# A decoder layer's pipelined loop: an iteration reordered on TensorE, VectorE and ScalarE, and one copy moved from VectorE to ScalarE

**Trace summary.** How to read it: one execution, slowest core, us unless ns; L and a number is a source line. 1 busy time by engine, 2 the same in 40 slices (tenths; PEclk the granted TensorE clock), 3 DMA queues, 4 the chain that set the end, 5 groups by cost and what they waited for, 6 DMA issues and landing times. The chain is left out here.

```text
span 577.3 us, 15312 instructions
## 1 busy us (share of the span) xinstructions
PE 490.5 (85%) x4995; PEld 377.9 (65%) x4996; DVE 352.1 (61%) x1276; ACT 247.5 (43%) x700; POOL 271.9 (47%) x270
## 2 busy tenths in 40 slices
PE   0557879999999999999979668999999999999920
PEld 0436657777777777777857555777777777777710
DVE  2765898888988889888896862333333333333325
ACT  2224435665556655556544412343433434343400
POOL 1322125644456444464445351646666665666630
PEclk9997999999999999999988969999999999999975
DMA  7620221223312223122244123778777666666669
GB/s 227 194 97 7 66 68 58 88 77 96 105 58 89 84 90 105 59 88 87 86 140 141 40 79 79 127 142 154 132 119 115 111 109 102 110 107 110 90 140 335
DMA packets 56779, 62.22 MB, mean 108 GB/s; under 512 B 7664, under 2 KB 51088, under 8 KB 56720
## 3 DMA queue, kind: packets, MB, share of 16 engines
q1 hardware_dynamic: 39984, 39.95, 23.4%
q0 software_dynamic: 14448, 19.31, 20.4%
q10 hardware_dynamic: 2288, 2.18, 1.2%
HBM read 33.18 MB, written 28.23 MB: 106 GB/s over the span
## 5 line engine op out<-in xcount | busy, mean ns | idle before, releaser
L1639 PE MATMUL scores<-up_s,xn1T 128*128 x316 | 106.6, 460 | 0.7 <-ACT xn1T L742 0.7
L529 POOL DMA_INDIRECT acc<-yspace,xspace x40 | 62.5, 1562 | 50.8 <-DVE yspace L1224 33.5
L1648 PE MATMUL scores<-down_s,xn2T 88*128 x316 | 82.2, 382 | 0.6 <-ACT xn2T L750 0.6
L1219 DVE TENSOR_TENSOR xn<-xn,scores 128x176 f32<-128x176 f32 x79 | 26.6, 337 | 89.6 <-ACT xn L746 89.6
L529 POOL DMA_INDIRECT acc<-yspace,probT x39 | 60.7, 1557 | 37.9 <-DVE yspace L1224 21.6
L491 POOL TENSOR_TENSOR kr<-kr,ks 128x256 f32<-128x256 f32 x16 | 11.6, 723 | 114.6 <-DVE ks L1122 114.6
L1639 PEld LDWEIGHTS scores<-up_s,xn1T 128*128 128x128 f32 x316 | 53.7, 190 | 17.7 <-issue 0.9
L1648 PEld LDWEIGHTS scores<-down_s,xn2T 88*128 88x128 f32 x316 | 53.7, 190 | 6.2 <-issue 0.8
L750 ACT ACTIVATE xn2T<-scores 88x256 f32<-88x256 f32 x79 | 29.9, 379 | 56.8 <-PE scores L1655 56.8
L746 ACT ACTIVATE xn<-scores 128x176 f32<-128x176 f32 x79 | 25.0, 317 | 64.7 <-PE scores L1639 64.7
L1342 PE MATMUL scores<-xn3T_all,sup_s 128*128 128x128 f32 x360 | 48.4, 288 | 2.7 <-POOL xn3T_all L461 2.7
(11 more groups left out here) (234 smaller groups left out, 1041.9 us busy)
## 6 DMA issues: line engine op xcount, KB each, us to landing
up_s<-in_upw SPq DMA_DIRECT2D x16, 352.0 KB
xspace<-routed SPq DMA_DIRECT2D x40, 136.5 KB
probT<-routed SPq DMA_DIRECT2D x39, 136.5 KB, 2.5
acc<-zeros SPq DMA_DIRECT2D x34, 128.0 KB, 3.0
down_s<-in_downw SPq DMA_DIRECT2D x16, 176.0 KB
routed<-pad SPq DMA_DIRECT2D x17, 136.5 KB, 3.2
xn3T_all<-acc SPq DMA_DIRECT2D x4, 512.0 KB, 6.4
out<-xres SPq DMA_DIRECT2D x4, 512.0 KB, 4.2
```

The costliest lines, as they stand in the source:

```text
L529: pool.indirect_dma_start(acc[k % 2], bass.IndirectOffsetOnAxis(ap=xg[k][:, D:D + 1].bitcast(I32), axis=0), y[k], None, compute_op=ALU.add ...
L1219: dve.tensor_tensor(act_, sil, SB[0][:, INTER:2 * INTER], op=ALU.mult).then_inc(S["a_done"], 1)
L1639: last = pe.matmul(SB[0][:, 0:2 * INTER], xgT[:, h * P:h * P + P], up_s[:, bass.ds(e, 1), h, :].rearrange("p a n -> p (a n)"), start=h == ...
L1648: last = pe.matmul(SB[1 + 2 * (k % 2)][:, 0:D], aT[:, h, :], down_s[:, bass.ds(e, 1), h, :].rearrange("p a n -> p (a n)"), start=h == 0, s ...
```

**Timings so far.**

| what | value |
|---|---|
| median of 3 runs | 578.97 us (578.97 to 580.36) |
| profiled execution: time, span | 579.09 us, 577.3 us |
| one iteration of the first loop, each of three in a row around 176 to 230 us | 17.95 us |
| busy in one of these iterations: PE, DVE, ACT, POOL | 16.85, 15.70, 10.41, 8.90 us |
| granted TensorE clock in these iterations | 1.00 |
| 300 to 577 us, mostly the second loop: PE, DVE busy | 238.86, 108.64 of 277 us |

**Task.**

```python
x = x + _L0_attn_ref(_layernorm(x), Wq, Wk, Wv, ...)           # first norm
x = x + _L0_xattn_ref(_layernorm(x), ctx, pos, ctx_pos, ...)   # second norm
x = x + _L0_ffn_ref(_layernorm(x), gate_w, experts, shared)    # third norm

# cross-attention
q, k = apply_axial_rope(x @ Wq, pos), apply_axial_rope(k, ctx_pos)
w = softmax(einsum('bqhd,bkhd->bhqk', q, k) * scale)
out = einsum('bhqk,bkhd->bqhd', w, v) @ Wout + bout
# feed-forward
cw = _combine_weights(xt, gate_w)     # softmax, best 2 groups, best 4 experts in them
out = sum_e cw[:, e] * (swiglu(xt @ up[e].T) @ down[e].T)
out = out + swiglu(xt @ shared_up.T) @ shared_down.T
```

**Change tried.**

- DVE: in iterations from n = 3 on, the steps of the best groups, the rotation of the queries and the weighted sum (`turned_sum`, `sum_reciprocal`, `divided`, `turned_back`) are interleaved in one function, `best_and_rotated`; the reciprocal of the exponentials' sum and the count are at other places; `shared_product` follows all of it. The copy `gate_in` leaves the loop.
- ACT: `exp_gate` comes ahead of `queries_in`; `rotated_keys` follows the exponentials of the self-attention; `rotated_queries` precedes the copy of `p1T`; a new `normalised_in` makes the copy that `gate_in` made, ahead of `probabilities(b, 0)`.
- PE: `av(1)` and the queries come ahead of `shared_gate`; `rotated_queries` stands between `shared_gate` and `shared_lift`.

```diff
 # ScalarE
+            def normalised_in(t):
+                act.wait_ge(S["xn3Tp_done"], t + 1)
+                if not first(t):
+                    act.wait_ge(S["xn3T_kept"], t)
+                act.activation(xn3T[:], B6[:, 0:D], ACT.Copy).then_inc(S["xn3T_ev"], 1)
...
                     probabilities(c, 1)
+                if live(3):
+                    exp_gate(d)
                 if live(1):
                     queries_in(b)
-                    rotated_keys(b)
...
-                if live(3):
-                    exp_gate(d)
+                if live(1):
+                    rotated_keys(b)
...
                     shared_silu(early(n))
+                if live(1):
+                    rotated_queries(b)
...
                     act.activation(p1T[:], B5[:, 0:P], ACT.Copy).then_inc(S["p1T_ev"], 1)
-                if live(1):
-                    rotated_queries(b)
...
                     next_qkv(n + 1)
+                if live(2):
+                    normalised_in(c)
                 if live(1):
                     probabilities(b, 0)
 # VectorE
+            def best_and_rotated(n, a, b, c, d):
+                cosine, odd, even = rope(B6, qr, qs, b, "qs_done")
+                if more(n):
+                    normalised(0, n + 1)
+                group_maxima(d)
+                best_two(d)
+                turned_sum(c)
+                best_places(d)
+                sum_reciprocal(c)
+                places_float(d)
+                dve.wait_ge(S["q_done"], b + 1)
+                cosine()
+                groups_hot(d)
+                odd()
+                groups_mask(d)
+                even()
+                masked(d)
+                queries_sum(b)
+                exponential_sum(a)
+                divided(c)
+                turned_back(c)
...
                     slots(n - 4)
+                if live(4):
+                    count(n - 4)
...
-                    dve.reciprocal(rsum1[:], sum1[:]).then_inc(S["rsum1_done"], 1)
                 if live(3):
-                    best_groups(d, 0, n + 1 if more(n) else None)
+                    best_and_rotated(n, a, b, c, d)
...
-                if live(4):
-                    count(n - 4)
-                if live(1):
-                    dve.wait_ge(S["q_done"], b + 1)
-                    rope(B6, qr, qs, b, "qs_done")
-                    dve.wait_ge(S["qs_done"], b + 1)
-                    dve.tensor_tensor(qs[:], qr[:], qs[:], op=ALU.add).then_inc(S["qsum_done"], 1)
                 if early(n) is not None:
                     shared_product(early(n))
-                if live(2):
-                    weighted_sum(c)
...
-                if live(2):
-                    gate_in(c)
 # TensorE
                     rotated_keys(b)
+                if live(2):
+                    pe.wait_ge(S["prob_done"], 2 * c + 2)
+                    av(1).then_inc(S["av_done"], 1)
+                if live(1):
+                    pe.wait_ge(S["xn2T_ev"], b + 1)
+                    queries()
                 if early(n) is not None:
...
                     shared_gate(early(n))
                 if live(1):
-                    pe.wait_ge(S["xn2T_ev"], b + 1)
-                    queries()
+                    rotated_queries(b)
                 if early(n) is not None:
                     shared_lift(early(n))
                 if live(0):
...
                     pe.transpose(B5[:, 0:P], p1[:], ident[:]).then_inc(S["p1Tp_done"], 1)
-                if live(2):
-                    pe.wait_ge(S["prob_done"], 2 * c + 2)
-                    av(1).then_inc(S["av_done"], 1)
-                if live(1):
-                    rotated_queries(b)
-                if live(0):
```

More of the change, by code:

```diff
@@ L853, in normalised, with group_maxima, best_two, best_places @@
                 ln_step4(k, t, (xn1, xn2, xn3)[k], ("xn1_done", "xn2_done", "xn3_done")[k])
-            def best_groups(d, k=0, t=None):
+            def group_maxima(d):
                 dve.wait_ge(S["lex_done"], d + 1)
                 dve.reduce_max(gmax[:, 0:GROUPS], lex[:].rearrange("p (g e) -> p g e", g=GROUPS), AX.X).then_inc(S["r_step"], 1)
-                if t is not None and k:
-                    ln_step1(k, t)
+            def best_two(d):
                 after(d, 1)
                 dve.max(gtop[:], gmax[:]).then_inc(S["r_step"], 1)
-                if t is not None and k:
-                    ln_step2(k, t)
+            def best_places(d):
                 after(d, 2)
                 dve.max_index(gidx[:], gtop[:], gmax[:]).then_inc(S["r_step"], 1)
-                if t is not None and k:
-                    ln_step3(k, t)
+            def places_float(d):
                 after(d, 3)
                 dve.tensor_copy(gidf[:], gidx[:, 0:TOPG]).then_inc(S["r_step"], 1)
-                if t is not None:
-                    normalised(k, t)
+            def groups_hot(d):
                 after(d, 4)
@@ L876, in best_groups, with groups_mask, masked @@
                                   iota[:, None, 0:GROUPS].to_broadcast([P, TOPG, GROUPS]), op=ALU.is_equal).then_inc(S["r_step"], 1)
+            def groups_mask(d):
                 after(d, 5)
                 dve.tensor_tensor(gm[:], ghot[:, 0, :], ghot[:, 1, :], op=ALU.add).then_inc(S["r_step"], 1)
+            def masked(d):
                 after(d, 6)
@@ L881, in best_groups @@
                                   gm[:, :, None].to_broadcast([P, GROUPS, E // GROUPS]), op=ALU.mult).then_inc(S["r_step"], 1)
+            def best_groups(d, k=0, t=None):
+                group_maxima(d)
+                if t is not None:
+                    ln_step1(k, t)
+                best_two(d)
+                if t is not None:
+                    ln_step2(k, t)
+                best_places(d)
+                if t is not None:
+                    ln_step3(k, t)
+                places_float(d)
+                if t is not None:
+                    normalised(k, t)
+                groups_hot(d)
+                groups_mask(d)
+                masked(d)
             def weigh_experts(d, c=None):
@@ L959, in positions, with turned_sum, sum_reciprocal, divided @@
                 dve.tensor_tensor(slotE[:], B7[:, 0:E], base_e[:], op=ALU.add).then_inc(S["slotE_done"], 1)
-            def weighted_sum(c):
+            def turned_sum(c):
                 dve.wait_ge(S["av_done"], c + 1)
                 dve.transpose(avT[:].rearrange("p b r -> p (b r)"), B4[:]).then_inc(S["avT_step"], 1)
+            def sum_reciprocal(c):
                 dve.wait_ge(S["avT_step"], 3 * c + 1)
                 dve.reciprocal(rden[:], avT[:, :, 16:18]).then_inc(S["avT_step"], 1)
+            def divided(c):
                 dve.wait_ge(S["avT_step"], 3 * c + 2)
+                dve.wait_ge(S["qsum_done"], min(c + 2, T))
                 dve.tensor_tensor(o2.rearrange("p (b h d) -> p b h d", h=2, d=HD),
@@ L970, in weighted_sum, with turned_back @@
                                   rden[:, :, :, None].to_broadcast([P, 16, 2, HD]), op=ALU.mult).then_inc(S["avT_step"], 1)
+            def turned_back(c):
                 dve.wait_ge(S["avT_step"], 3 * c + 3)
@@ L974, in weighted_sum, with exponential_sum, queries_sum @@
                 dve.transpose(o2T[:], o2).then_inc(S["o2T_ev"], 1)
+            def weighted_sum(c):
+                turned_sum(c)
+                sum_reciprocal(c)
+                divided(c)
+                turned_back(c)
+            def exponential_sum(a):
+                dve.wait_ge(S["p1_done"], 2 * a + 2)
+                if not first(a):
+                    dve.wait_ge(S["x1_done"], a)
+                dve.reciprocal(rsum1[:], sum1[:]).then_inc(S["rsum1_done"], 1)
+            def queries_sum(b):
+                dve.wait_ge(S["qs_done"], b + 1)
+                dve.tensor_tensor(qs[:], qr[:], qs[:], op=ALU.add).then_inc(S["qsum_done"], 1)
+            def best_and_rotated(n, a, b, c, d):
+                cosine, odd, even = rope(B6, qr, qs, b, "qs_done")
+                if more(n):
+                    normalised(0, n + 1)
+                group_maxima(d)
+                best_two(d)
+                turned_sum(c)
+                best_places(d)
+                sum_reciprocal(c)
+                places_float(d)
+                dve.wait_ge(S["q_done"], b + 1)
+                cosine()
+                groups_hot(d)
+                odd()
+                groups_mask(d)
+                even()
+                masked(d)
+                queries_sum(b)
+                exponential_sum(a)
+                divided(c)
+                turned_back(c)
             def cross_out(c):
@@ L1024, in step @@
                     slots(n - 4)
+                if live(4):
+                    count(n - 4)
                 if n < 3:
                     stats_of(((1,), (), range(12, T))[n])
-                if live(0):
-                    dve.wait_ge(S["p1_done"], 2 * a + 2)
-                    if not first(a):
-                        dve.wait_ge(S["x1_done"], a)
```

(44 more changed lines are left out.)

**Predicted.** VectorE was taken to pace the first loop, but later scores behind TensorE's lift half to cost 0.5 us in each of 12 iterations: 6 us, less about 1.5 us in one other, giving 583.5 us, between 574 and 591; slower 0.59.

**Outcome.** The kernel now needs 5.3% more time.

| what | before | after |
|---|---|---|
| median | 578.97 us (578.8 to 580.36, 4 runs) | 609.68 us (607.9 to 611.78, 4 runs) |
| ratio to before | 1 | 1.0526 (95% interval 1.0484 to 1.0569) |
| span of the profiled execution | 577.3 us | 609.9 us |
| an iteration of the first loop that carries the shared expert | 17.95 us, nearly all alike | 19.71 us and 21.1 us, by turns from 109 us on |
| first to last update of `xres` with the self-attention (start, line 1061; 1145 after) | 28.57 to 292.85 us | 28.90 to 323.84 us |

The kernel became 5.3% slower. Nearly all of it lies in the first loop: the profiled execution is 32.6 us longer, and 30.7 us of that lie between the loop's first and last update of `xres` (264.3 us before, 294.9 us after).

The account below looks back on a forecast made before the run.

Parts of the forecast that it names:

- Turned queries, lift half and product lie between the sum of the queries and the scores: First loop: turned queries 0.5 us, lift half 1.5, product 0.55, then scores; near 2.8 us from the sum's end, before 1.0.
- The sum itself ends only about 1.0 us sooner: VectorE's sum of the queries, first loop: about 1.0 us sooner, with the weighted sum's transposition and reciprocal now ahead.
- The scores start some 0.8 us later: Cross-attention's scores on TensorE, first loop: start 0.8 us later, behind the longer chain from the sum of the queries.
- the 0.6 us that VectorE's late first maxima were to hide: VectorE used to reach the first maxima 0.6 us after the scores' end, hiding part of the scores' 0.8 us delay.
- 6 us more in the 12 iterations with the shared expert, 1.5 us less in the one that has the new order without it: First loop: about 0.5 us more in each of 12 iterations, 6 us; about 1.5 us less in the one without shared expert.
- Were nothing else to wait, an iteration would lose about 2 us: First loop: VectorE's filled wait, removed copy and separated routing steps save about 2 us per iteration, some 25 us in all.
- ScalarE's new copy delays the second half of the probabilities by about 0.4 us: First loop, ScalarE: the copy of the turned third norm delays the probabilities' second half by about 0.4 us.

**Why the direction was right and the size wrong.**

The forecast was slower, 583.5 us (574 to 591); it is slower, 609.68 us, far outside the range. The main cause: VectorE's cast of the places of the best groups (`gidf`, two numbers per row) now lies beside GpSimd's making of the blocked keys (`kblk`, 1.89 us) and is held until they end: 1.64 us, in place of 0.24 us before and 0.10 us with the keys out of its way. It stands at the head of a chain that ends in the cross-attention's scores: sum of the queries on VectorE, turned queries on TensorE, the 1.5 us lift half of the shared expert, which TensorE's new order had just put there, and what TensorE does behind it. With one wait added on GpSimd, so that the keys start behind the weighted sum, the changed kernel took 587.02 us with all orders kept; with the lift half put back ahead of the turned queries, and the cast still held, 586.7 us; with the lift half put back and the keys late, 582.99 us.

The table measures each start from the start of the same operation in an iteration, GpSimd's sum of the rotated keys:

| kernel | sum of the queries, us | scores, us | iteration, us |
|---|---|---|---|
| before | 7.41 | 8.80 | 17.95 |
| changed, short and long iterations | 7.40, 7.39 | 10.76, 12.14 | 19.71, 21.09 |
| changed, gate half made twice | 7.40 | 10.76 | 19.72 |
| changed, lift half ahead again | 7.41 | 9.60 | 18.55 |
| changed, keys later | 5.87 | 9.47 | 18.66 |
| changed, lift half ahead again and keys later | 5.87 | 8.99 | 18.19 |

The iteration is the start of the scores plus 8.95 to 9.2 us in every kernel: that start sets it.

- **Turned queries, lift half and product lie between the sum of the queries and the scores, near 2.8 us from the sum's end in place of 1.0: right in size.** From start to start it is 10.76 - 7.40 = 3.36 us in place of 1.39 us, 1.97 us more, against 1.8 us forecast. The last link was another: the forecast had the scores follow VectorE's product of the two halves, but that ends 0.46 us ahead of them; they wait in TensorE's stream for the self-attention's product, whose input is turned behind the lift half. That delay, too, comes from the lift half's new place.
- **"The sum itself ends only about 1.0 us sooner": wrong, the step that failed.** It starts no sooner at all (7.40 against 7.41 us). The reorder did save 1.54 us (5.87 us with the keys out of the way, even more than I had put in), but the held cast took all of it back. I had followed the semaphores alone. The rows of the kernel before held the warning: its cast ended with the keys, 198.72 and 198.70 us, and the second normalisation, with one tensor read from SBUF and one written to it beside GpSimd's sum of the keys, took 0.80 us at 193.19 us, against 0.40 us for its like at 198.64 us. The Trainium skill's page "SBUF — State Buffer", section "Who interferes with whom", says that VectorE and GpSimd share a pair of SBUF ports by an exclusive lock, that copies and casts may need it, and that the one which issues second is blocked until the first is done. The trace agrees: the cast begins 0.27 us behind the keys, is held to within 0.02 us of their end, and is 0.10 us long without them.
- **"The scores start some 0.8 us later": mis-sized.** They start 1.96 us later in the short iterations (10.76 against 8.80 us). With the keys put later it is 0.67 us (up to 0.23 us of it is the late keys' own), and the kernel takes 587.02 us, inside the range: what I had forecast was, in the main, the changed kernel without the collision. Of the 0.6 us that VectorE's late first maxima were to hide, 0.2 us showed: from the scores' start to the iteration's end it is 8.95 us in place of 9.15 us.
- **6 us more in the 12 iterations with the shared expert, 1.5 us less in the one that has the new order without it: both mis-sized, the second with the wrong sign.** The 12 iterations lost 28.2 us. The one without the shared expert, where no lift half stands in the chain, took 3.1 us more (20.80 in place of 17.71 us): its cast is held too (1.65 us), its sum of the queries starts 0.91 us later, and its scores run at half the clock (2.01 in place of 1.12 us).
- **The clock was not in the sum.** TensorE idles 1.9 us ahead of the turned queries, and in about each second iteration its granted clock then falls to half: the lift half takes 2.77 in place of 1.50 us, and the iteration 1.4 us more. With the shared expert's gate half made twice (12 more products in that idle time) the idle time is 0.54 us, the clock stays, and the kernel takes 603.03 us in place of 609.68 us. Idle time alone doesn't decide it: the kernel before, in the iteration without the shared expert, idled 2.86 us ahead of the turned queries (up to 76.01 us), and the granted clock behind it was 1.00. The Trainium skill's page "TensorE: Matmul & The Clock Gate", section "What's actually happening", says that the throttled level is the default and that activity releases it. The runs agree in that more matrix work kept the clock up and shortened the iteration. Why about each second iteration is hit, with the same idle time in all, was not tried and stays open.
- **"Were nothing else to wait, an iteration would lose about 2 us": something else did wait.** With the keys late and the lift half put back, VectorE waits 0.95 us for the self-attention's product, and the iteration is 18.19 us, no shorter than before. Of these 18.19 us at most 0.15 us is the added wait's own, so that by this estimate 18.04 us would be left without it. The scores wait for TensorE, ScalarE and the keys, not for VectorE's sum of work alone.
- **ScalarE's new copy delays the second half of the probabilities by about 0.4 us: right in kind, 0.27 us.** From GpSimd's sum of the rotated keys to the probabilities' end it is 2.65 us in place of 2.38 us, and VectorE waits 0.31 us for the product made of them; in the changed kernel that wait lies ahead of a cast that is held until the keys end anyway. The copy alone, in the kernel before, gives 577.21 us, 0.45% faster (ratio 0.9932 to 0.9979), with 1.56 us of waiting for the exponentials in place of 1.40 us.

The mean of a short and a long iteration rose by 2.46 us, from 17.95 to (19.71 + 21.1) / 2 = 20.41 us (over all 12 it is 28.2 / 12 = 2.35 us, since seven of them are short). On the way back that is 0.69 us for the clock (20.41 to 19.72), 1.06 us for the cast (to 18.66), 0.47 us for the order, with the keys' wait one step sooner (to 18.19), and 0.24 us that stay. The shares depend on the way: with the order undone first it gives 1.86 us together with the clock, and the cast then only 0.36 us. They are links of one chain, not separate costs.

**What to carry to other kernels.**

Before an operation is moved in time, look at what the neighbouring engine runs at its new place. The semaphores didn't show that VectorE's cast waits for GpSimd's tensor operation; a tiny operation with a long row that ends with another engine's row did. An instruction put between a producer and its consumer on an in-order engine is paid in full once the producer is late (here 1.97 us more from the sum of the queries to the scores); and where a reorder opens idle time on TensorE, read the granted clock behind it.

**What the runs showed of the hardware that was not expected.**

- More matrix work made the kernel faster: 12 further products per iteration in TensorE's idle time, 603.03 against 609.68 us.
- One more wait on GpSimd made the kernel 23 us faster, 587.02 against 609.68 us, since it kept a 1.89 us operation on GpSimd from lying beside a 0.10 us cast on VectorE.
- An operation with two inputs in SBUF is held in the same way. In the second and third iteration of the changed kernel, which don't have the new order on VectorE, the sum of the queries met the keys and took 1.35 and 0.88 us in place of 0.42 us (timeline):

```profile
37.76 1.89 POOL L502 TENSOR_TENSOR kblk<-kT,hmask 128x1024 f32<-128x1024 f32 x1 [4.21 <-ACT kT L646]
38.58 1.35 DVE L1040 TENSOR_TENSOR qs<-qr,qs 128x256 f32<-128x256 f32 x1
...
55.28 1.89 POOL L502 TENSOR_TENSOR kblk<-kT,hmask 128x1024 f32<-128x1024 f32 x1 [3.43 <-ACT kT L646]
56.56 0.88 DVE L1040 TENSOR_TENSOR qs<-qr,qs 128x256 f32<-128x256 f32 x1
```

Both end 0.27 to 0.28 us behind the keys. So the added waits put the keys behind the division of the weighted sum, which has two inputs in SBUF too.
